# Masks ahead of roots in the gated attention; experts and later layers in one program block, semaphores cleared and reused inside it; stack presets by DMA

**Trace summary.** The page is one execution under the profiler, slowest core; times in us unless marked ns, Lnnn a source line. Parts: engine busy times, 40 slices in busy tenths (PEclk is TensorE's granted clock), DMA queues, the critical chain, the costliest instruction groups (busy, mean ns, idle before and its releaser), DMA issues. The chain is left out here.

```text
span 792.5 us, 10794 instructions
## 1 busy us (share of the span) xinstructions
PE 495.7 (63%) x3522; PEld 344.6 (43%) x3522; DVE 473.5 (60%) x1058; ACT 285.8 (36%) x549; POOL 268.0 (34%) x318
## 2 busy tenths in 40 slices
PE   2389678782656898249995165444878777591007
PEld 2265577651434477239995023311334333240006
DVE  1766998942446453215552587567668783376984
ACT  1234000004544561015563110113556567267544
POOL 1600443451244307724553342452223211006700
PEclk9968998996675897659998587556889999796557
DMA  5650000002250201151113100122222200000001
GB/s 153 125 74 0 1 0 0 0 2 81 89 150 2 106 1 45 47 152 38 36 35 92 41 1 0 31 74 73 71 79 66 76 23 3 0 1 0 0 0 53
DMA packets 42510, 36.14 MB, mean 46 GB/s; under 512 B 5487, under 2 KB 37564, under 8 KB 42460
## 3 DMA queue, kind: packets, MB, share of 16 engines
q1 hardware_dynamic: 39676, 30.62, 14.2%
q0 software_dynamic: 2784, 4.89, 2.0%
HBM read 23.72 MB, written 11.58 MB: 45 GB/s over the span
## 5 line engine op out<-in xcount | busy, mean ns | idle before, releaser
L1888 DVE TENSOR_REDUCE neg_max<-PS 128x4 f32<-128x1024 f32 x64 | 76.5, 1222 | 28.9 <-PE PS L1565 28.2
L1753 ACT ACTIVATE pt<-PS 128x1024 f32<-128x1024 f32 x64 | 65.6, 1025 | 49.6 <-PE PS L1590 49.5
L1000 ACT ACTIVATE hid<-PS,b1T 128x128 f32<-128x128 f32 x156 | 44.7, 368 | 67.3 <-PE PS L841 67.3
L472 POOL TENSOR_TENSOR qs<-state,qT 128x1024 f32<-128x1024 f32 x16 | 38.0, 2387 | 83.8 <-DVE state L1082 67.1
L1082 DVE TENSOR_TENSOR_SCAN state<-rhoT,upd 128x256 f32<-128x256 f32 x64 | 54.8, 916 | 1.2
L561 POOL DMA_INDIRECT y_dram<-hid,xs x39 | 37.6, 965 | 49.9 <-DVE hid L1276 49.9
L638 PE MATMUL PS<-wo_rep,qs 128*128 128x128 f32 x256 | 38.0, 319 | 19.2 <-POOL qs L472 19.2
L305 DVE TENSOR_SCALAR xnw<-X,mv,rstd 128x128 f32<-128x128 f32 x80 | 31.4, 520 | 27.6 <-POOL rstd L337 21.3
L638 PEld LDWEIGHTS PS<-wo_rep,qs 128*128 128x128 f32 x256 | 36.7, 232 | 22.3 <-issue 22.3
L1601 PE MATMUL PS<-pt,v 128*32 128x256 f32 x512 | 43.1, 411 | 1.1 <-ACT avT L1759 0.6
L841 PE MATMUL PS<-hid 128*128 128x128 f32 x312 | 43.6, 285 | 0.0
(11 more groups left out here) (355 smaller groups left out, 1202.0 us busy)
## 6 DMA issues: line engine op xcount, KB each, us to landing
max_bc<-max_dram SPq DMA_DIRECT2D x8, 512.0 KB, 4.0
parts_dram<-qk_parts SPq DMA_DIRECT2D x8, 384.0 KB, 2.8
xs_dram<-pad_rows SPq DMA_DIRECT2D x4, 650.0 KB, 12.4
xs<-xs_dram SPq DMA_DIRECT2D x4, 650.0 KB, 7.3
w2a<-in_L_ffn_We SPq DMA_DIRECT2D x8, 256.0 KB, 5.4
w1a<-in_L_ffn_We SPq DMA_DIRECT2D x1, 2048.0 KB, 9.0
xs<-y_dram SPq DMA_DIRECT2D x4, 512.0 KB, 5.6
q_st<-parts_dram SPq DMA_DIRECT2D x16, 96.0 KB
```

Of the source, the lines that this page charges most:

```text
L472: pool.tensor_tensor(qs[g][:], state[g][:], qT[:, ds(b * T, T)].unsqueeze(1).broadcast_to([P, HALF, T]), ALU.mult).then_inc(s1[f"qs{g}"], 1)
L1000: act.activation(hid2[i % 2][:, k, :], PS[:, i % 2, ts(k, P)], ACT.Silu, bias=b1T[:, ds(now + k, 1)]).then_inc(s3["t_hid"], 1)
L1753: act.activation(pt[n % NPB][:], PS[:, 4:6, :].rearrange("p h (n t) -> p h n t", t=T), ACT.Exp).then_inc(s5["exp_ready"], 1)
L1888: dve.tensor_reduce(neg_max[:, :, :, g].rearrange("p n h -> p h n"), PS[:, ts(f % 2, HG), :].rearrange("p h (n t) -> p h n t", t=T), axis= ...
```

**Old kernel.**

- median of the runs: 795.54 us
- the profiled execution, its span: 794.71 us, 792.5 us
- mean granted TensorE clock: 0.799
- busy: PE, VectorE, ScalarE, GpSimd: 495.7, 473.5, 285.8, 268.0 us
- gated attention, loop over its 8 batches: about 196 to 254 us
- last expert result scattered; first retention statistics: 428.16 + 0.96 us; 445.31 us
- retention layer: about 444 to 508 us
- sixth layer: about 690 to 792 us

**Reference program.**

```python
x = x + _L0_attn_ref(_layernorm(x), ...)
# second: gated attention, 8 batches, 4 heads, 256 tokens
log_D = where(tril, cs - cs.T, -inf) + ig.T          # causal mask
C = (qk / sqrt(DH)) * exp(log_D - max(log_D))
normalizer = maximum(abs(sum(C)), exp(-max_log_D))
h = (C / (normalizer + EPS)) @ v
x = x + (h - mean(h)) * rsqrt(var(h) + 1e-5) * outnorm_scale
# third: 8 experts, 2 per token
tg, ti = top_k(softmax(relu(xf @ Wr1 + br1) @ Wr2 + br2), 2);  tg = softmax(tg / 2)
out = shared(xf) + sum_e w_e[:, None] * (silu(xf @ We1[e] + be1[e]) @ We2[e] + be2[e])
x = x + out
# fourth: retention
state = scan(lam * state + v);  y = layernorm(q * state) * ln_gamma + ln_beta
x = x + (y * silu(x @ Wg.T)) @ Wo.T
# fifth: attention, 16 heads of 8
x = x + softmax(q @ k.T) / sqrt(E) @ v @ Wp.T + bp
x = x + _L1_ffn_ref(_layernorm(x), ...)
```

**Change tried.** Three parts. (1) On GpSimd, mask(b) is ahead of root(b - 4), where it was behind root(b - 3). (2) The program's second and third blocks become one, and the block between them goes. The semaphores of the earlier stages are cleared by GpSimd while it serves expert tile 5, and the later layers take their numbers; their engines first wait for one increment of `reused`. The experts' results are read back after that into a tile of their own, with one semaphore for each chunk, and are added to `X` chunk by chunk inside the retention pipeline. (3) The eight whole-tile memsets of `q_st` and `k_st` go; two small tiles are set, and 16 DMAs spread them over the 16 rows of each half that the stacking does not write.

```diff
                 mask(1)
                 mask(2)
-                for b in range(3, B):
-                    root(b - 3)
+                mask(3)
+                for b in range(4, B):
                     mask(b)
+                    root(b - 4)
+                root(B - 4)
                 root(B - 3)
...
                 for i in range(NTI):
                     pool.wait_ge(s3["y_ready"], i + 1)
+                    if i == CLEAR_TILE:                      # CLEAR_TILE = 5
+                        pool.wait_ge(s2["v_ready"], NCH)
+                        clear(pool, used)
+                        pool.sem_inc(reused, 1)
...
-                for c in range(NCH):                         # VectorE, end of the second block
-                    dve.wait_ge(s3[f"y_in{c // 2}"], 32)
-                    xc = X[:, ts(c, TPC), :]
-                    step(dve.tensor_tensor(xc, y_tok[:, ts(c, TPC), 0:D], xc, ALU.add))
-                    step(dve.tensor_tensor(xc, y_tok[:, ts(c, TPC), D:2 * D], xc, ALU.add))
-        stage.close()
-        ids = sorted(x.num for x in held)
-        sems.close()
-        held.clear()
-        with nc.Block() as block:
-            @block.gpsimd
-            def _(pool):
...
-                        pool.sem_clear(range(lo, hi + 1))
...
-        with nc.Block() as block:
...
             def _(sp):
-                sp.wait_ge(s5["st_zero"], 2 * NST)
+                sp.wait_ge(reused, 1)
+                for i in range(NY):
+                    sp.wait_ge(s3[f"y_out{i}"], 16 * ((NTI - 1 - i) // NY + 1))
+                for c in range(NCH):
+                    sp.dma_start(y_tok[:, ts(c, TPC)], y_dram[2 * CH * c:2 * CH * (c + 1)].rearrange("(n p k) d -> p n (k d)", p=P, k=2)).then_inc(s4[f"y_in{c}"], 16)
+
+                sp.wait_ge(s5["fill_set"], 2)
+                for i in range(NST):
+                    for n, st in enumerate((q_st[i], k_st[i])):
+                        for par in range(HG):
+                            sp.dma_start(st[HROW * par + SR:HROW * par + HROW], fill[0:HROW - SR, n].unsqueeze(1).broadcast_to([HROW - SR, NG, T])).then_inc(s5["st_fill"], 16)
...
             def _(pool):
+                for i in range(NY):
+                    pool.wait_ge(s3[f"y_out{i}"], 16 * ((NTI - 1 - i) // NY + 1))
+                pool.memset(fill[:, 0], 0.0).then_inc(s5["fill_set"], 1)
+                pool.memset(fill[:, 1], 1.0).then_inc(s5["fill_set"], 1)
...
-                    if c < NST:
-                        pool.memset(q_st[c][:].bitcast(F32), 0.0).then_inc(s5["st_zero"], 1)
-                        pool.memset(k_st[c][:], 1.0).then_inc(s5["st_zero"], 1)
...
             def _(pe):
+                pe.wait_ge(reused, 1)
...
+                    if f == 0:                               # the attention's first scores
+                        pe.wait_ge(s5["st_fill"], 32 * HG * NST)
...
             def _(act):
+                act.wait_ge(reused, 1)
...
             def _(dve):
+                dve.wait_ge(reused, 1)
+                dve.wait_ge(s4["y_in0"], 16)
                 dve.wait_ge(s4["lam_ready"], 1)
...
+                def take_experts(c):
+                    dve.wait_ge(s4[f"y_in{c}"], 16)
+                    xc = X[:, ts(c, TPC), :]
+                    for k in range(2):
+                        dve.tensor_tensor(xc, y_tok[:, ts(c, TPC), ts(k, D)], xc, ALU.add).then_inc(s4["y_added"], 1)
+                        dve.wait_ge(s4["y_added"], 2 * c + k + 1)
+
                 for k in range(NCH + 4):
-                    for lag, part in ((0, lambda c: ln_stats(dve, s4, c)), (1, retain), (2, inner_stats), (3, gate), (0, lambda c: ln_apply(dve, s4, c)),
+                    for lag, part in ((0, take_experts), (0, lambda c: ln_stats(dve, s4, c)), (1, retain), (2, inner_stats), (3, gate), (0, lambda c: ln_apply(dve, s4, c)),
                                       (2, inner_apply), (4, add)):
```

More of the change, by code:

```diff
@@ L45, in sem, with clear @@
             return held[-1]
+        def clear(pool, ids):
+            for lo in ids:
+                if lo - 1 not in ids:
+                    hi = lo
+                    while hi + 1 in ids:
+                        hi += 1
+                    pool.sem_clear(range(lo, hi + 1))
         PS = ctx.enter_context(nc.psum_tensor("PS", [P, 8, 512], F32))
@@ L62, in prog @@
         ln_half = sb("ln_half", [P, TPC])
+        lam = sb("lam", [P, 1])
         ctxT = sb("ctxT", [P, NTOK])
@@ L94, in prog @@
         TLOAD = 10
+        CLEAR_TILE = 5
         xs_dram = nc.dram_tensor("xs_dram", [(NTI + 1) * P, XW], F32).ap()
@@ L352, in prog @@
         w1a = loc("w1a", [P, E, I]); xs = loc("xs", [P, NTI + 1, XW])
-        y_tok = xs[:].rearrange("p n d -> p (n d)")[:, 0:2 * NT * D].rearrange("p (n d) -> p n d", d=2 * D)
         hot = loc("hot", [P, NT, E]); tot = loc("tot", [P, E, NT]); inc = loc("inc", [P, E, NT])
@@ L377, in prog @@
             "tok_ps", "abs_sum", "h_ready", "hvar_ready", "root_step", "hrs_ready", "x_added", "half_set", "v_ps", "v_ready")})
-        s3 = ln_sems("s3", ("xn_ready",))
+        used = sorted(x.num for x in held)
+        sems3 = ExitStack()
+        reused = ctx.enter_context(nc.semaphore("reused"))
+        own3 = sems3.enter_context(nc.semaphore("own3"))
+        s3 = {n: sems3.enter_context(nc.semaphore("s3_" + n)) for n in ("bn_ready", "mv_ready", "ve_ready", "rstd_ready", "xn_ready")}
         s3.update({n: ctx.enter_context(nc.semaphore("s3_" + n)) for n in ("sent0", "sent1", "y_out0", "y_out1", "y_out2", "y_out3")})
-        s3.update({n: sem("s3_" + n) for n in (
+        s3.update({n: sems3.enter_context(nc.semaphore("s3_" + n)) for n in (
             "xT_ps", "xnT_ready", "r1_ps", "r1_ready", "ones_ready", "lg_ps", "route", "exp_ready", "e2_ready", "wgt_ready", "wgt_one",
@@ L385, in prog @@
             "consts", "xs_set", "xs_stored", "w_in", "rank_ps", "row_end", "xs_ps", "xsT_ready", "t_up_ps", "t_hid", "t_down_ps", "y_ready",
-            *[f"xs_in{i}" for i in range((NTI + 1) // TLOAD)], "y_in0", "y_in1")})
+            *[f"xs_in{i}" for i in range((NTI + 1) // TLOAD)])})
         inner = ExitStack()
@@ L448, in _ @@
                     sp.dma_start(xs[:, i:i + TLOAD], xs_dram[i * P:(i + TLOAD) * P].rearrange("(n p) d -> p n d", p=P)).then_inc(s3[f"xs_in{i // TLOAD}"], 16)
-                for i in range(NY):
-                    sp.wait_ge(s3[f"y_out{i}"], 16 * ((NTI - 1 - i) // NY + 1))
-                for c in range(NCH):
-                    sp.dma_start(y_tok[:, ts(c, TPC)], y_dram[2 * CH * c:2 * CH * (c + 1)].rearrange("(n p k) d -> p n (k d)", p=P, k=2)).then_inc(s3[f"y_in{c // 2}"], 16)
             @block.gpsimd
@@ L1306, in prog @@
[L1306 to L1335, removed]
@@ L1338, in prog @@
[L1338 to L1346, removed]
@@ L1349, in prog @@
[L1349 to L1379, removed]
-        with nc.Block() as block:
+            stage.close()
@@ new lines, in prog @@
+            sems.close()
+            s4 = ln_sems("s4")
+            s4.update({n: sem("s4_" + n) for n in (
+                "xT_ps", "xnT_ready", "proj_ps", "gate_ready", "lam_ready", "lam_row_ready", "ret_ready", "y_ready", "yT_ps", "bn2_ready", "mv2_ready",
+                "ve2_ready", "rstd2_ready", "yn_ready", "ynT_ps", "zlin_ready", "z_ready", "o_ps", "x_added", "y_in0", "y_in1", "y_in2", "y_in3", "y_added")})
+            QP, KP = (0, 0, 0, 1, 1, 2), (0, 1, 2, 0, 1, 0)
+            SR = DK * len(QP)
@@ new lines, in prog @@
+            MP = 3
+            HG = 2
+            NG = H // HG
+            HROW = P // HG
+            MR = HROW - MP
+            RUNS = ((0, 3), (3, 5), (5, 6))
+            STACKED = 16 * HG * 2 * len(RUNS)
+            NST = 4
+            NPB = 4
+            NSTEP = B * NG
+            AHEAD = NG + 5
+            MSTEPS = 2 * MP - 1
+            s5 = ln_sems("s5")
+            s5.update({n: sem("s5_" + n) for n in (
+                "xT_ps", "xnT_ready", "fill_set", "st_fill", "parts_out", "prep_ps", "qk_ready", "part_step", "parts_ready", "stack_in0", "stack_in1", "stack_in2", "stack_in3",
+                "first_ps", "max_ready", "max_step", "maxT_ps", "maxrow_ready", "maxrow_in", "second_ps", "exp_ready", "av_ps",
+                "avT_ready", "o_ps", "oden_ready", "otok_ready", "oT_ps", "oT_ready", "proj_ps", "bias_added", "x_added")})
@@ new lines, in prog @@
+            NQ = NCH * IC6
+            MAXES = 5
+            MX, MU, MG, MS, MO = range(MAXES)
+            LN6_AT = [NG * b + 6 for b in (2, 4, 6)]
+            LN6_TURN = [NG * 6 + 5, NG * 6 + 6, NG * 7 + 2]
+            s6 = ln_sems("s6")
+            s6.update({n: sem("s6_" + n) for n in (
+                "consts", "xT_ps", "xnT_ready", "big_ready", "top_ready", "topT_ps", "toprow_ready", "top_ps", "scale_step", "xq_step", "up_ps", "evac",
+                "u_shift", "u_int", "g_shift", "g_int", "sig", "sig_shift", "sig_int", "gs", "gs_shift", "o", "o_shift", "o_int", "down_ps", "x_added", "stored")})
```

(34 more changed lines are left out.)

**Forecast.** One engine's order was taken to hold the others back, with TensorE the next limit in the gated attention. Masks 12, boundary 6.5 and presets 4.3 sum to 23 us: 795.5 - 23 = 772.5 us, range 763 to 783 us (8 in 10).

**Outcome.** Run time went down by 3.9%.

The changed kernel took 763.76 us (median of four runs, 757.53 to 767.16) against 793.6 us before (four runs): a ratio of 0.9614, 95% interval 0.9528 to 0.9699, 30 us less. The forecast was 772.5 us.

The account below looks back on a forecast made before the run.

Parts of the forecast that it names:

- That the mask behind the root closed a loop: Gated attention: mask(b) stands behind root(b - 3), which needs VectorE's previous batch; ScalarE waits 22.5 us over five batches.
- That TensorE would then set a batch at 5.9 us, worth 12 us: Gated attention: with the loop open TensorE limits; a batch takes 5.9 us, 2.4 us less, five times.
- That ScalarE and VectorE, at 3.8 us a batch each, would not bind: Gated attention, masks moved ahead: these two engines, at 3.8 us each, don't limit the batch.
- That the statistics would begin 7.8 us sooner: Boundary before the retention layer: only the first chunk's two adds, 1.4 us, remain ahead, so statistics begin 7.8 us sooner.
- That 1.3 us of the six other adds would come back: Retention pipeline: the second chunk's adds fall into a TensorE wait, 1.3 us of the others returns; boundary gains 6.5 us.
- That the memsets cost 4.3 us in two normalisations: Retention layer: normalisations of 3.01 and 3.47 us beside GpSimd's memsets would fall towards 1.11 us, gaining 1.9 + 2.4 us.
- That the clearing of the semaphores costs nothing and the fill transfers are over in time: GpSimd's result buffers cover the clearing; the 16 fill transfers end long before the first stack is used.
- Boundary and presets together: Boundary before the retention layer, 6.5 us, and the memsets beside its normalisations, 4.3 us: gains put at 10.8 us.
- That the clock could take part back: Main doubt: in the dense stages behind, the clock could take back part of the gain; no size given.
- the masks' term: Gated attention: moving each mask one root earlier gains 12 us, 2.4 us in each of five batches.
- The strongest way to no gain: Masks' wait becomes TensorE's at lower clock, six adds cost 4 us per chunk, fills delay first stacks: 793 us.

**Why the prediction was right in direction and too small.**

The change made the kernel faster by 30 us (a ratio of 0.9614, interval 0.9528 to 0.9699), where 23 us had been forecast. The main cause is the order of masks and roots on GpSimd: put into the old kernel alone it took 22 us off (773.93 us against 795.97), and taken out of the new one alone it cost 21.5 us (785.26 against 763.76), or 19 us when each is set beside the runs of the old kernel that were taken with it. The remainder of the change, without the masks, is worth 795.97 - 785.26 = 10.7 us.

- **That the mask behind the root closed a loop: right.** ScalarE had waited for the mask five times, 4.5 us each; after the change it did not wait for it in any of these batches, and with the old order back the 22.5 us of waiting were back.
- **That TensorE would then set a batch at 5.9 us, worth 12 us: this step failed.** A batch took 3.95 us, and the stretch from the first to the last coefficient shrank from 52.4 to 30.4 us, by 22.0. The forecast took TensorE's 5.65 us of busy time as its work. They had been measured at a granted clock of 0.64, in a loop full of waits; with the waits gone the clock was 1.00 and the same instructions took 3.12 us. In the kernel with the old order put back the clock in the loop was 0.50 to 0.70 again, so the low clock came with the order. No run took the waits away and kept the low clock, so whether a batch would have been 5.9 us then is not shown.
- **That ScalarE and VectorE, at 3.8 us a batch each, would not bind: wrong for the same reason.** They were busy for 3.66 and 3.88 of 3.95 us. Doubling two of TensorE's transposes left a batch at 3.9 us. An added operation of VectorE made the loop 1.6 us longer in all, not in every batch, and in one batch ScalarE waited 1.5 us for a mask again. GpSimd was near full too, 3.63 of 3.95 us, so which of the three sets a batch stays open.
- **That the statistics would begin 7.8 us sooner: a little small.** They begin 9.05 us sooner after the last scatter (8.1 us against 17.15). The first chunk's adds now start when its own data have landed, 1.3 us sooner than with one semaphore for two chunks.
- **That 1.3 us of the six other adds would come back: in the right direction, its size below the scatter.** With all eight adds in front again the statistics began 6.1 us later and the retention layer ended 5.8 us later: some 0.3 us of them is paid in the pipeline, less than the 2 us by which that stretch scatters.
- **That the memsets cost 4.3 us in two normalisations: right in mechanism, its worth not settled.** The two took 3.01 and 3.47 us, and 1.11 each with the memsets gone; with the memsets back, 3.01 and 3.47 again, and the stage was 71.1 us, where it was 65.6. But that kernel's median, 762.8 us, is no higher than the 763.76 of the change: in the two profiled executions stages that the edit does not touch differed by 8.3 us, at different clocks.
- **That the clearing of the semaphores costs nothing and the fill transfers are over in time: right.** The experts' stretch, from the first row sent to the last result scattered, took 128.1 us with the clearing in it and 128.2 us in the old kernel with only the order of masks and roots changed. The last fill was issued at 429.97 us and TensorE first read the stacks at 500.1 us.
- **Boundary and presets together** were put at 10.8 us. In the traces they are 14.0 us: 5.8 for the adds' place, 5.5 for the memsets, and the remaining 2.7 for barrier, clearing and table load, close to the 3.0 read from the statistics' start with the adds in front. Stage lengths scatter: with only the masks' order different the same stretch was 67.5 instead of 65.6 us, and 81.3 instead of 79.6, so each of these terms is good to some 2 us, and the last is hardly above that.
- **That the clock could take part back: in the profiled execution it went that way, by luck of that execution.** It was 5.0 us later at the first coefficient, ahead of the change, and lost 4.3 us in the routing behind it, both at lower clocks; other executions with the changed code lost neither. So 772.5 was missed by less than the masks' term alone was off, 22.0 us instead of 12. The strongest way to no gain, 793 us, asked for a wait for TensorE at a lower clock in the place of the mask's; the clock went the other way.

**What to carry to other kernels.**

A busy time of TensorE is only work at the clock beside it: before using it as the next limit of a loop whose wait is to go, look at the granted clock, and work out the length at full clock as the other bound. When one engine serves two kinds of request in turn, look for the request that others need first and whose inputs are long there, and put it ahead. A gain of half a per cent is to be looked for in the stage's own length in the trace, since the medians of four runs do not separate it from the clock's scatter.

**What the runs showed of the hardware.**

- Four normalisations of VectorE (1.11 us together) took 3.01 us beside GpSimd's two memsets of 0.95 and 1.95 us; the longest single one lasted 2.90 us, as long as both memsets together. The Trainium skill, "SBUF — State Buffer", section "Who interferes with whom", says that VectorE's `tensor_scalar` can enter a mode that takes a port pair shared with GpSimd, held exclusively for a whole instruction; the trace agrees, and here the wait went on over two instructions back to back. One such case is left in the changed kernel: four normalisations of the attention behind the retention layer took 3.86 us beside a run of GpSimd operations of 0.61 and 1.15 us, as they did before the change (3.87 us).
- In the new loop a small operation of VectorE with both inputs in SBUF took 0.60 us beside a mask and 0.15 without one, in neighbouring batches of one execution. The same section of the Trainium skill has VectorE contend with GpSimd's reads when it has two inputs in SBUF; this agrees too. The timeline of the changed kernel:

```profile
224.96 1.22 POOL L494 TENSOR_SCALAR_AFFINE_SELECT max_bc<-max_bc 128x512 f32<-128x512 f32 x2
225.01 0.60 DVE L1145 TENSOR_TENSOR den<-den,floor_col 128x8 f32<-128x8 f32 x1
...
228.97 0.15 DVE L1145 TENSOR_TENSOR den<-den,floor_col 128x8 f32<-128x8 f32 x1
```

- The same code at the start of the kernel ran 4.6 us longer in the execution of the changed kernel than in that of the kernel before (its first scan at 82.6 and at 78.0 us), with a granted clock of 0.50 instead of 0.68 from 40 to 60 us. All eight profiled executions fall into these two groups: three had 0.50 there and their first coefficient at 202.1 or 202.2 us, five had 0.67 or 0.68 and theirs at 196.8 to 197.3 us.
